# A hybrid layer with routed experts on one core: turned tokens stay on chip, a fifth shared block moves ahead of the experts, and the final sums follow their own scales

## The chip, the core and the metric

The kernel runs on one core of a Trainium2 chip. The metric is the device time of one execution in microseconds (us). The kernel before takes 1023.41 us (median of 3 runs, 1022.49 to 1027.02). The profiled execution, from which every duration below comes, took 1026.7 us; 1023.8 us of it lie between its first and its last instruction (its span).

## The reference

The input is 2 x 2048 tokens of 256 channels, fp32. Two sublayers follow each other, each as x + layernorm(f(layernorm(x))).

```python
# f of the first sublayer: a Mamba-2 scan plus an MLP
residual = hidden_states
hs = _layernorm(hidden_states, ln_w, ln_b)
attn = _mamba2(hs, W_in, dt_bias, A_log, D, norm_w, W_out)
mlp = jax.nn.gelu(hs @ fc1_w + fc1_b, approximate=True) @ fc2_w + fc2_b
return attn + mlp + residual
...
# f of the second: 8 experts, 2 per token, and a shared one for all tokens
logits = xf @ gate_w.T
probs = jax.nn.softmax(logits.astype(jnp.float32), axis=-1)
topk_p, topk_i = jax.lax.top_k(probs, K)
comb = (jax.nn.one_hot(topk_i, E, dtype=jnp.float32) * topk_p[..., None]).sum(axis=1).astype(x.dtype)
h = jax.nn.silu(h1) * h2                      # h1 = xf @ w1.T, h2 = xf @ w2.T, 176 wide
eo = jnp.einsum('eni,eci->enc', h, w3)
y = jnp.einsum('enc,ne->nc', eo, comb).reshape(Bq, Tq, Cq)
sh = jax.nn.silu(xf @ sw1.T) * (xf @ sw2.T) @ sw3.T       # shared expert, 352 wide
return y + sh.reshape(Bq, Tq, Cq)
```

The change touches the second sublayer alone.

## The kernel before

The 4096 tokens are 32 tiles of 128; four tiles are a block (512 tokens), and there are NB = 8 blocks. The engines run programs of their own, in the order in which they are written, and meet at semaphores. `xa` holds all tokens on chip throughout. There are five stages.

1. A loop over the 8 blocks computes the first sublayer (0 to 640 us).
2. Turning. For each block n, VectorE normalizes it (`normed`, L1025) into one of two buffers (`v`, `hs_sh`), from which SyncE stores it to `normed_x` in DRAM (L383), and TensorE transposes it (`turn_block`, L631). ScalarE writes the high half of the result to `fr[n % 2]` (`high_of`, L1346) and VectorE the low half (`low`, L1034); TensorE multiplies the pair with one column group of the shared weights and the router's (`third_part`, L477 to L479), and turns the logits (L654). With only two `fr` buffers, each of 1 MB, SyncE spills blocks 0 to 5 to `turned_x` (`spill`, L379), and `high_of` and `low` of block n wait until block n - 2 has been spilled. The order of the blocks later is 6, 7 (still on chip) and then 0 to 5 (`ORDER`), each reloaded when a buffer is free (`reload`, L392).
3. Routing beside shared blocks. VectorE computes the softmax, the two best experts and the slot of each token (L1075 to L1134), then builds one-hot matrices in four rounds (`one_hots`, L1141 to L1146), which TensorE multiplies (`inverse`, L711) to get for each slot its token (`gidx`, L1167). Between these steps the engines work through HB = 4 shared blocks: `halves(q, m)` on TensorE (up to two products of six matmuls each), `silu_sh` (L1375) on ScalarE, `gate_sh(q, m)` (L1072) on VectorE, `down(q)` (L693) on TensorE, and `store_sh` (L1383), from which SyncE stores `yst` to `shared_y` (L399).
4. Experts. 72 slot tiles: GpSimd gathers 128 token rows from `normed_x` (L1563), TensorE turns and multiplies them with the weights of one expert in `w12_s` and `w3_s`, and GpSimd scatters the result to `routed_y` (L1576). All 8 experts' `w12_s` (2.8 MB) is loaded during the last pass of stage 1 (L368), `w3_s` (1.4 MB) at the start of stage 2 (L373).
5. The last stage. SyncE loads each tile's two routed rows (`yl`, L409) and, for tiles of stage 3's blocks, the shared result (`sl`, L411); buffers for eight tiles (YL = 8). `mix(u)` on VectorE handles the pair of tiles 2u and 2u + 1: L1212 (with `sl`) or L1216 (straight from the PSUM banks that `down` writes), then L1226, then statistics (L1230, L1233). Per group of four tiles GpSimd makes scales (`last_scales`, L1587 to L1590), ScalarE applies them to `acc` (`norm_four`, L1429) and GpSimd adds the result to `xa` (`last_adds`, L1597). From tile 8 on, a mix waits until the sum of the tile 8 places earlier is done (`out_ready`), since it takes over that `acc` buffer. The other four shared blocks run beside this; `SEQ` gives the order of the pairs, and those of blocks computed here stand where `down` has just finished.

GpSimd issues the last stage in this order, so that the sums of a group stand behind the scales of the next:

```python
last_scales(0)
for g in range(1, NT // CH):
    last_scales(g)
    last_adds(g - 1)
last_adds(NT // CH - 1)
```

Of the kernel before, what the change touches and what calls it, by code (L numbers as in the profile page):

```python
# [6 lines left out]
F32 = mybir.dt.float32  # L7
F32R = mybir.dt.float32r
# [78 lines left out]
def build(nc, x, w_in, w_out, fc1, fc2, w12, w3, cst, rows, sel, out):  # L87
# [5 lines left out]
    fr_dram = nc.dram_tensor("turned_x", (NB, P, 2 * KD * TB), F32, kind="Internal").ap()  # L93
# [3 lines left out]
    with ExitStack() as ctx:  # L97
# [98 lines left out]
        w12_s = sb("w12_s", [P, KD, NE * 2 * EI])  # L196
        w12_sh = sb("w12_sh", [P, KD, SH])
# [12 lines left out]
        fr = [sb(f"fr{q}", [P, 2 * KD * TB], F32R)[:].rearrange("p (a k n) -> p a k n", a=2, k=KD) for q in range(2)]  # L210
# [20 lines left out]

        RT = [sr(f"RT{q}", [P, NT * NE])[:] for q in range(8)]
# [36 lines left out]
        s_xn, s_fsp, s_frl = ([sem(f"{n}{b}") for b in range(2)] for n in ("s_xn", "s_fsp", "s_frl"))  # L269
# [57 lines left out]
        ORDER = [NB - 2, NB - 1] + list(range(NB - 2))  # L327
        HB = NB // 2
# [4 lines left out]
        SEQ = [0, 1, 2, 3, 8, 9, 4, 10, 11, 5, 12, 13, 6, 7, 14, 15]  # L333
# [5 lines left out]
        def late_tile(s):  # L339

            return ORDER[late(s) // CH] * CH + late(s) % CH

# [11 lines left out]
        def _(sp):  # L354
# [13 lines left out]
            sp.dma_start(w12_s[:], w12_d[:, :, SH:]).then_inc(s_w12, 16)  # L368
# [1281 lines left out]
```

## Time and profile before

| stage | us from the span's start | length, us | TensorE busy, us | VectorE busy, us |
|---|---|---|---|---|
| 1 first sublayer | 0 to 640 | 640 | 603.7 | 455.0 |
| 2 turning | 640 to 686.4 | 46.4 | 29.4 | 23.9 |
| 3 routing, 4 shared blocks | 686.4 to 746.8 | 60.4 | 56.6 | 48.2 |
| 4 experts | 746.8 to 936 | 189.2 | 186.5 | 55.5 |
| 5 last stage, 4 shared blocks | 936 to 1023.8 | 87.8 | 53.8 | 53.9 |
| whole span | | 1023.8 | 929.9 | 636.6 |
| profiled execution | | 1026.7 | | |

Busy time is the time in which an engine executes instructions. A stage in which no engine is busy all the time is set by waits: the timeline shows in square brackets how long an engine was idle before an instruction and who released it. "issue" there means that the profile shows no releaser. TensorE's granted clock is given as a share of its full 2.4 GHz; at 0.50 it runs at 1.2 GHz.

### The profile page before, as it was taken

The page shows a single profiled execution, that of the slowest core. Times are in us where ns is not written, and L with a number is a line of the kernel's source. Part 1 is how long each engine was busy: PE and PEld are TensorE (multiplying, and loading weights), DVE is VectorE, ACT ScalarE, POOL GpSimd, SP SyncE. Part 2 cuts the span into 40 slices and gives each one's busy share as a digit, 9 for nine tenths or more (in the row PEclk, how much of TensorE's full clock was granted, in tenths as well). Part 3 has the DMA queues.
Part 4 walks back from the last instruction along what each step waited for, and adds up shares of the span by engine and source line. Part 5 has one row for each costly group of instructions (what it writes and reads, how often), then busy time and mean ns, then how long its engine had stood idle before and what let it go on. Part 6 is the DMA issues. An engine that isn't in the chain of part 4 may idle for free. (4 is left out here: it accounts for less than half of the span.)

```text
span 1023.8 us, 15251 instructions
## 1 busy us (share of the span) xinstructions
PE 929.9 (91%) x4588; PEld 700.6 (68%) x4589; DVE 636.6 (62%) x1353; ACT 368.2 (36%) x779; POOL 500.7 (49%) x648
## 2 busy tenths in 40 slices
PE   3899999999999999999999998579899999999870
PEld 2668768668768668678678676458667777777660
DVE  5676776776777677677676676558823232333764
ACT  1623623623623623523613622351133333332321
POOL 1256255355355364364364374101467777773444
PEclk9999999999999999999999999589999999999986
DMA  7300000000000000000000030763243333335862
GB/s 259 103 1 1 0 0 0 0 0 0 0 0 0 0 0 0 0 0 0 0 0 0 0 141 0 254 227 113 81 138 103 102 102 102 102 102 159 288 180 87
DMA packets 37891, 67.74 MB, mean 66 GB/s; under 512 B 4759, under 2 KB 26615, under 8 KB 36079
## 3 DMA queue, kind: packets, MB, share of 16 engines
q1 hardware_dynamic: 27979, 44.04, 12.7%
q0 software_dynamic: 7056, 19.28, 6.0%
q10 hardware_dynamic: 2836, 4.18, 1.2%
q8 instruction: 9, 0.15, 0.1%
q14 instruction: 11, 0.09, 0.0%
HBM read 41.27 MB, written 26.21 MB: 66 GB/s over the span
## 5 line engine op out<-in xcount | busy, mean ns | idle before, releaser
L937 DVE TENSOR_TENSOR_SCAN mid<-X,ident 128x512 f32<-128x512 f32 x64 | 78.3, 1223 | 44.1 <-PE X L557 44.1
L744 PE MATMUL W<-w_s,he_sh 128*128 x300 | 101.4, 460 | 1.7 <-ACT he_sh L1408 1.7
L1563 POOL DMA_INDIRECT xl<-normed_x,gidx x75 | 73.7, 983 | 27.1 <-issue 20.1
L1576 POOL DMA_INDIRECT routed_y<-ob,sidx x72 | 71.1, 988 | 27.6 <-issue 18.9
L477 PE MATMUL W<-split_h,split_w 128*128 128x512 f32 x176 | 77.1, 438 | 3.1 <-ACT split_h L1288 3.1
L1184 DVE TENSOR_TENSOR he_sh<-he_sh,W 128x176 f32<-128x176 f32 x74 | 25.0, 337 | 87.8 <-ACT he_sh L1399 84.3
L744 PEld LDWEIGHTS W<-w_s,he_sh 128*128 128x128 f32 x300 | 56.6, 189 | 22.2 <-issue 2.4
L1330 ACT ACTIVATE ygn<-yg 128x512 f32<-128x512 f32 x32 | 20.2, 630 | 138.2 <-POOL yg L1529 138.2
L478 PE MATMUL W<-split_h,split_w 128*128 128x512 f32 x176 | 69.9, 397 | 0.0
L479 PE MATMUL W<-split_h,split_w 128*128 128x512 f32 x176 | 69.2, 393 | 0.0
L1519 POOL TENSOR_TENSOR S<-S,dec 128x512 f32<-128x512 f32 x32 | 33.3, 1039 | 69.7 <-PE I L572 69.2
L592 PEld LDWEIGHTS Y<-xdt,M 128*128 128x128 f32 x512 | 59.6, 192 | 9.2 <-issue 9.2
L1399 ACT ACTIVATE he_sh<-W 128x176 f32<-128x176 f32 x74 | 23.5, 317 | 117.0 <-PE W L744 117.0
L592 PE MATMUL Y<-xdt,M 128*128 128x128 f32 (+1 forms) x512 | 63.1, 276 | 0.0
L1316 ACT ACTIVATE mid<-W,cs 128x512 f32<-128x512 f32 x64 | 43.1, 686 | 50.2 <-PE W L479 50.1
L1525 POOL TENSOR_TENSOR t<-t,dx 128x512 f32<-128x512 f32 x32 | 41.3, 1292 | 40.1 <-DVE t L997 40.1
L1464 POOL COPY nw<-mvb 128x4 f32<-128x4 f32 x9 | 1.7, 190 | 118.4 <-DVE mvb L830 118.4
L613 PE MATMUL W<-late,mid 128*128 128x256 f32 x256 | 58.7, 382 | 0.0
L613 PE MATMUL O<-late,mid 128*128 128x256 f32 x256 | 57.9, 379 | 0.0
L613 PEld LDWEIGHTS W<-late,mid 128*128 128x128 f32 x256 | 48.0, 190 | 12.3 <-issue 6.1
L613 PEld LDWEIGHTS O<-late,mid 128*128 128x128 f32 x256 | 48.0, 190 | 6.2
L1551 POOL TENSOR_TENSOR val_j<-one_j,val_b 128x1152 bf16<-128x1152 bf16 x4 | 13.1, 3281 | 78.7 <-DVE one_j L1143 78.7
(280 smaller groups left out, 2307.0 us busy)
## 6 DMA issues: line engine op xcount, KB each, us to landing
yl<-routed_y SPq DMA_DIRECT2D x32, 256.0 KB, 3.7
turned_x<-fr SPq DMA_DIRECT2D x6, 1024.0 KB, 6.2
fr<-turned_x SPq DMA_DIRECT2D x6, 1024.0 KB, 4.9
xa<-x SPq DMA_DIRECT2D x9, 512.0 KB, 3.5
out<-xa SPq DMA_DIRECT2D x32, 128.0 KB, 2.1
w_s<-w SPq DMA_DIRECT2D x1, 2816.0 KB, 11.3
normed_x<-v SPq DMA_DIRECT2D x4, 512.0 KB, 6.4
normed_x<-hs_sh SPq DMA_DIRECT2D x4, 512.0 KB, 6.3
```

The lines of the kernel that those rows point to most:

```text
L477: pe.matmul(bk[:, :], a, b, start=(k == 0), stop=False)
L478: pe.matmul(bk[:, :], a_lo, b, start=False, stop=False)
L479: mm = pe.matmul(bk[:, :], a, b_lo, start=False, stop=(k == KD - 1))
L592: mm = pe.matmul(Y[:, lo * HD:(lo + n) * HD], M[:, c % 2, h, :], xdt[:, c % 2, lo * HD:(lo + n) * HD], start=True, stop=True)
L613: mm = pe.matmul(OB[c % 2][:, 0:DM], gT[:, k, c * P:(c + 1) * P], fc2_s[:, k, :], start=(k == 0), stop=False)
L744: mm = pe.matmul(bk[:, 0:w], xT[:, k, :], w12_s[:, k, cols], start=(k == 0), stop=(k == KD - 1))
L937: dve.tensor_tensor_scan(L[:, h, :], X[(h + 1) % 2][:, :], ident4[:, :, :].rearrange("p c t -> p (c t)"), 0.0, ALU.mult, ALU.add).then_inc ...
L1316: act.activation(gT[:, f, :], W[(f + 2) % 3][:, :], ACT.Gelu_apprx_tanh, bias=f1b[:, f:f + 1]).then_inc(gelu_ready, 1)
L1519: pool.tensor_tensor(S[:], S[:], dec[:, c, :].unsqueeze(2).broadcast_to([P, JH, P]), ALU.mult).then_inc(s_scaled, 1)
L1525: pc.link(pool.tensor_tensor(t3[:], t2[:], dx[:], ALU.add))
L1563: pool.indirect_dma_start(xl[:, n % XL, :], None, xn_dram, column(gidx, min(n, SJ - 1))).then_inc(s_g[n % XL], 16)
L1576: pool.indirect_dma_start(yr_dram, column(sidx, n), ob[:, n % 4, :], None).then_inc(s_sc[n % 4], 16)
```

## The change

- `fr` has eight buffers, one for each block. The spills, the reloads and all waits on them are gone, and the shared blocks come in the order 0 to 7.
- The room is found by time sharing: `w12_s`, `xl` and `ob` lie over the `fr` buffers of blocks 0 to 4. So `w12_s` is loaded only when TensorE has finished the halves of block 3, and the first gathers wait for those of block 4. `w3_s` is loaded behind the last store to `normed_x` instead of ahead of the first.
- Five shared blocks (HB = 5) run beside the routing and three in the last stage; the orders of TensorE, VectorE and ScalarE and `SEQ` are rewritten to fit, and one more block passes through `shared_y`.
- In the last stage GpSimd sums a group directly behind its own scales.

```diff
-        fr = [sb(f"fr{q}", [P, 2 * KD * TB], F32R)... for q in range(2)]
+        HB = 5
+        fr = {n: turned(ctx, n) for n in range(HB, NB)}
+        for n in (1, 2, 3, 4, 0):
+            fr[n] = turned(halved, n)
+        halved.close()
+        w12_s = sb("w12_s", [P, KD, NE * 2 * EI])
...
-        ORDER = [NB - 2, NB - 1] + list(range(NB - 2))
-        HB = NB // 2
-        SEQ = [0, 1, 2, 3, 8, 9, 4, 10, 11, 5, 12, 13, 6, 7, 14, 15]
+        SEQ = [0, 1, 2, 10, 11, 3, 12, 13, 4, 5, 14, 15, 6, 7, 8, 9]
...
-            sp.dma_start(w12_s[:], w12_d[:, :, SH:]).then_inc(s_w12, 16)
...
-            sp.dma_start(w3_s[:], w3[SI:, :].rearrange("(k p) n -> p k n", p=EK)).then_inc(s_w3, 16)
...
             for n in range(NB):
                 sp.wait_ge(vf_ready, 4 * n + 4)
                 sp.dma_start(xn_d[:, n * CH:(n + 1) * CH, :], vv[n % 2][:]).then_inc(s_xn[n % 2], 16)
-                if 1 <= n < NB - 1:
-                    spill(n - 1)
+            sp.dma_start(w3_s[:], w3[SI:, :].rearrange("(k p) n -> p k n", p=EK)).then_inc(s_w3, 16)
             for q in range(HB):
-                reload(q + 2)
+                if q == 3:
+                    sp.wait_ge(h2_done, 3 * 4)
+                    sp.dma_start(w12_s[:], w12_d[:, :, SH:]).then_inc(s_w12, 16)
...
-                if s == 0:
-                    reload(NB - 2)
-                if s == 2 * HB:
-                    reload(NB - 1)
...
             def low(n):
-                if n >= 2:
-                    dve.wait_ge(g3_done, n - 1)
-                    dve.wait_ge(s_fsp[n % 2], 16 * (n // 2))
...
             def high_of(n):
-                if n >= 2:
-                    act.wait_ge(g3_done, n - 1)
-                    act.wait_ge(s_fsp[n % 2], 16 * (n // 2))
...
             halves(2, 2)
+            halves(3, 0)
             inverse(1)
-            halves(3, 0)
             down(2)
+            halves(3, 1)
+            halves(3, 2)
             inverse(2)
-            halves(3, 1)
+            halves(4, 0)
+            down(3)
+            halves(4, 1)
+            halves(4, 2)
             inverse(3)
-            halves(3, 2)
-            down(3)
+            down(4)
...
             pool.wait_ge(gidx_ready, 1)
+            pool.wait_ge(h2_done, 3 * HB)
...
-            last_scales(0)
-            for g in range(1, NT // CH):
+            for g in range(NT // CH):
                 last_scales(g)
-                last_adds(g - 1)
-            last_adds(NT // CH - 1)
+                last_adds(g)
```

SyncE's queue in stages 2 and 3, before. `w_s` stands for `w12_s` and `w3_s`, `hs_sh` for the second of the two buffers of normalized tokens.

```order
14 L368 DMA w_s<-w 128x2x2816
...
17 L373 DMA w_s<-w 88x16x256
18 L383 DMA normed_x<-v 128x4x256
19 L383 DMA normed_x<-hs_sh 128x4x256
20 L379 DMA turned_x<-fr 128x2048
...
31 L383 DMA normed_x<-hs_sh 128x4x256
32 L392 DMA fr<-turned_x 128x2048
33 L399 DMA shared_y<-yst 128x2x256 x2
```

And the same queue in the changed kernel:

```order
16 L383 DMA normed_x<-v 128x4x256
17 L383 DMA normed_x<-hs_sh 128x4x256
...
23 L383 DMA normed_x<-hs_sh 128x4x256
24 L384 DMA w_s<-w 88x16x256
25 L393 DMA shared_y<-yst 128x2x256 x6
26 L389 DMA w_s<-w 128x2x2816
27 L393 DMA shared_y<-yst 128x2x256 x4
```

The weights of the experts now stand behind the stores of the tokens (`w3_s`) and behind the sixth of ten stores of shared results (`w12_s`); nothing of `turned_x` is left.

GpSimd in the last stage, before: scales of groups 0 and 1 (`r`), the four sums of group 0 (`xa`), scales of group 2, sums of group 1.

```order
241 L1587 TENSOR_SCALAR r<-mv 128x4
...
245 L1587 TENSOR_SCALAR r<-mv 128x4
246 L1588 TENSOR_TENSOR r<-r,nhalf 128x4
247 L1589 TENSOR_TENSOR r<-mv,r 128x4
248 L1590 TENSOR_SCALAR r<-r 128x4
249 L1597 TENSOR_TENSOR xa<-xa,acc 128x256 x4
250 L1587 TENSOR_SCALAR r<-mv 128x4
```

And in the changed kernel:

```order
241 L1569 TENSOR_SCALAR r<-mv 128x4
242 L1570 TENSOR_TENSOR r<-r,nhalf 128x4
243 L1571 TENSOR_TENSOR r<-mv,r 128x4
244 L1572 TENSOR_SCALAR r<-r 128x4
245 L1579 TENSOR_TENSOR xa<-xa,acc 128x256 x4
246 L1569 TENSOR_SCALAR r<-mv 128x4
```

The sums of each group moved ahead of the next group's scales, so they no longer wait for that group's mixes; instead GpSimd stands at them until ScalarE has scaled the group's own tiles.

## Rows read from the trace of the kernel before

**Rows 1.** The page, busy time of each engine with its share of the span.
```profile
PE 929.9 (91%) x4588; PEld 700.6 (68%) x4589; DVE 636.6 (62%) x1353; ACT 368.2 (36%) x779; POOL 500.7 (49%) x648
```
**Rows 2.** Windows: stretch, length, busy us per engine (count), clock, DMA share, GB/s.
```profile
640.00:657.70 17.70, 6.74 (x22) 4.72 (x22) 7.19 (x21) 6.13 (x8) 2.77 (x3) 0.50 0.71 201
657.70:671.00 13.30, 13.15 (x67) 10.09 (x68) 10.25 (x25) 6.69 (x12) 0.00 (x0) 0.78 0.99 380
671.00:686.40 15.40, 9.48 (x56) 6.45 (x54) 6.46 (x19) 8.17 (x15) 0.00 (x0) 0.93 0.64 240
...
686.40:746.80 60.40, 56.55 (x285) 45.92 (x285) 48.23 (x78) 10.81 (x17) 17.86 (x8) 0.96 0.28 102
746.80:936.00 189.20, 186.45 (x888) 139.96 (x887) 55.51 (x146) 66.42 (x224) 139.97 (x144) 1.00 0.33 102
936.00:1023.80 87.80, 53.80 (x215) 42.27 (x213) 53.92 (x140) 20.92 (x40) 35.88 (x65) 0.83 0.59 193
```
**Rows 3.** Timeline of stage 2, VectorE and SyncE: start, us, instruction, [idle before].
```profile
642.67 3.44 SPq L383 DMA_DIRECT2D normed_x<-v  x1
656.35 1.38 DVE L1025 TENSOR_SCALAR v<-xa,mvf_all,rsf_all 128x256 f32<-128x256 f32 x4 [10.44 <-issue]
```
**Rows 4.** The page, DMA issues: operation, count, KB each, us to landing.
```profile
xa<-x SPq DMA_DIRECT2D x9, 512.0 KB, 3.5
w_s<-w SPq DMA_DIRECT2D x1, 2816.0 KB, 11.3
normed_x<-v SPq DMA_DIRECT2D x4, 512.0 KB, 6.4
```
**Rows 5.** Timeline of stage 2, TensorE and ScalarE.
```profile
657.79 1.97 PE L631 MATMUL X<-cs,v 128*128 128x128 f32 x8 [8.92 <-DVE v L1025]
668.66 1.09 PE L631 MATMUL W<-cs,hs_sh 128*128 128x128 f32 x8
673.20 1.09 ACT L1346 ACTIVATE fr<-W 128x512 fp32r<-128x512 f32 x2 [3.33 <-DMA turned_x<-fr]
```
**Rows 6.** Timeline of stage 3, TensorE and its weight loads.
```profile
705.53 0.19 PEld L477 LDWEIGHTS X<-fr,wsh 128*128 128x128 f32 x1
...
706.94 0.16 PEld L477 LDWEIGHTS X<-fr,wsh 128*96 128x96 f32 x1
...
744.22 2.76 PE L693 MATMUL Y<-w_sh,he_sh 128*128 128x256 f32 x12
```
**Rows 7.** Timeline of the last stage, VectorE.
```profile
940.78 0.48 DVE L1212 SCALAR_TENSOR_TENSOR acc<-yl,cw,sl 128x256 f32<-128x256 f32 x1 [1.68 <-DMA sl<-shared_y]
...
957.66 0.48 DVE L1216 SCALAR_TENSOR_TENSOR acc<-yl,cw,O 128x256 f32<-128x256 f32 x1 [2.71 <-issue]
...
967.80 1.73 DVE L1212 SCALAR_TENSOR_TENSOR acc<-yl,cw,sl 128x256 f32<-128x256 f32 x2 [2.15 <-POOL xa L1597]
...
972.53 0.88 DVE L1226 SCALAR_TENSOR_TENSOR acc<-yl,cw,acc 128x256 f32<-128x256 f32 x2
...
1011.93 0.25 DVE L1233 BATCH_NORM_AGGREGATE mv<-st 128x2 f32<-128x6 f32 x2
```
**Rows 8.** Waits from 936 us on: who waited for whom, us in total, times, longest.
```profile
DVE acc L1216 <- issue: 9.7, 4, 2.7
...
DVE acc L1212 <- POOL xa L1597: 4.9, 2, 2.7
```
**Rows 9.** Groups by form from 936 us on: shapes, count, busy, mean ns, idle before.
```profile
L1072 DVE TENSOR_TENSOR he_sh<-hs_sh,X 128x512 f32<-128x512 f32 x4 | 2.6, 652 | 0.0
```
**Rows 10.** Timeline of the last stage, GpSimd.
```profile
956.84 2.81 POOL L1597 TENSOR_TENSOR xa<-xa,acc 128x256 f32<-128x256 f32 x4
...
1014.07 5.48 POOL L1597 TENSOR_TENSOR xa<-xa,acc 128x256 f32<-128x256 f32 x8
```
**Rows 11.** Windows of the last stage, columns as in rows 2.
```profile
940.00:950.00 10.00, 8.82 (x40) 6.90 (x39) 7.40 (x21) 1.01 (x2) 0.71 (x2) 1.00 1.01 347
...
990.00:1000.00 10.00, 7.70 (x23) 6.33 (x24) 7.18 (x18) 2.07 (x4) 4.69 (x8) 0.66 0.55 162
```

More of the change, by code:

```diff
@@ L194, in build @@
         first_part.close()
-        w12_s = sb("w12_s", [P, KD, NE * 2 * EI])
-        w12_sh = sb("w12_sh", [P, KD, SH])
+        with nc.sbuf_tensor("w12_sh", [P, KD, SH], F32) as w12_sh:
+            pass
+        yst = sb("yst", [P, 2, 2 * DM])
         rsm = sb("rsm", [P, 4, NT])
@@ L268, in build @@
         s_wsh = sem("s_wsh")
-        s_xn, s_fsp, s_frl = ([sem(f"{n}{b}") for b in range(2)] for n in ("s_xn", "s_fsp", "s_frl"))
+        s_xn = [sem(f"s_xn{b}") for b in range(2)]
         s_out = sem("s_out")
@@ L339, in late_tile @@
         def late_tile(s):
-            return ORDER[late(s) // CH] * CH + late(s) % CH
+            return late(s)
         def from_store(s):
@@ L671, in halves @@
                     pe.wait_ge(lgt_ready, NB)
-                if q >= 2 and m == 0:
-                    pe.wait_ge(s_frl[q % 2], 16 * (q // 2))
                 if m < SM - 1:
@@ L807, in _ @@
             pe.wait_ge(silu_ready, SJ + 2)
-            halves(4, 0)
-            halves(4, 1)
-            halves(4, 2)
+            for m in range(SM):
+                halves(HB, m)
             for q in range(HB + 1, NB):
@@ L1070, in gate_sh @@
                     dve.wait_ge(w3_done, 2 * ((u - 4) // 3 + 1))
-                half = hs_sh[:, m, :] if m < SM - 1 else hs3[:, ORDER[q], :]
+                half = hs_sh[:, m, :] if m < SM - 1 else hs3[:, q, :]
                 dve.tensor_tensor(he_sh[0:rows_of(m), u % 4, :], half, H2[m][0:rows_of(m), :], ALU.mult).then_inc(hes_ready, 1)
@@ L1155, in _ @@
             gate_sh(2, 1)
-            one_hots(2)
             gate_sh(2, 2)
             gate_sh(3, 0)
+            one_hots(2)
+            gate_sh(3, 1)
+            gate_sh(3, 2)
             one_hots(3)
-            gate_sh(3, 1)
+            gate_sh(4, 0)
+            gate_sh(4, 1)
             dve.wait_ge(inv_done, 2 * NT // KT1)
@@ L1243, in _ @@
             mix(4)
-            gate_sh(5, 1)
-            gate_sh(5, 2)
+            gate_sh(6, 1)
+            gate_sh(6, 2)
             mix(5)
-            gate_sh(6, 0)
+            gate_sh(7, 0)
             mix(6)
             mix(7)
-            gate_sh(6, 1)
-            gate_sh(6, 2)
-            mix(8)
-            gate_sh(7, 0)
-            mix(9)
-            mix(10)
             gate_sh(7, 1)
             gate_sh(7, 2)
-            for u in range(11, NT // 2):
+            for u in range(8, NT // 2):
                 mix(u)
@@ L1371, in silu_sh @@
                     for stored in s_xn:
-                        act.wait_ge(stored, 16 * HB)
+                        act.wait_ge(stored, 16 * (NB // 2))
                 if q >= 1:
@@ L1395, in _ @@
             silu_sh(3, 1)
+            silu_sh(4, 0)
+            store_sh(3)
+            silu_sh(4, 1)
             def silu(a, n):
@@ L1410, in _ @@
             take_x(0, 1)
-            store_sh(3)
+            store_sh(HB - 1)
             silu(0, 1)
@@ L1430, in norm_four @@
                                    scale=r5[:, g % 2, 1, u:u + 1]).then_inc(nrm_ready, 1)
-            silu_sh(4, 0)
-            silu_sh(4, 1)
             silu_sh(5, 0)
+            silu_sh(5, 1)
+            silu_sh(6, 0)
             norm_four(0)
-            silu_sh(5, 1)
+            silu_sh(6, 1)
             norm_four(1)
-            silu_sh(6, 0)
+            silu_sh(7, 0)
             norm_four(2)
-            silu_sh(6, 1)
-            norm_four(3)
-            silu_sh(7, 0)
-            norm_four(4)
             silu_sh(7, 1)
-            for g in range(5, NT // CH):
+            for g in range(3, NT // CH):
                 norm_four(g)
@@ L1565, in _ @@
             for stored in s_xn:
-                pool.wait_ge(stored, 16 * HB)
+                pool.wait_ge(stored, 16 * (NB // 2))
             pool.wait_ge(gidx_ready, 1)
+            pool.wait_ge(h2_done, 3 * HB)
             for n in range(XL):
```

43 lines of the change are left out of this document (17 added, 26 removed).

## The prediction, on record before the result was known

> **What bounds the kernel now.** I read the busy line of the page first: TensorE is busy for 91% of the span and no other engine for more than 62% [rows 1]. Then windows over the five stages, since a mean hides where that bound gives way [rows 2]: TensorE fills the expert stage (186.45 of 189.2 us) and, nearly, routing (56.55 of 60.4), but only 29.4 of 46.4 us of turning and 53.8 of the last 87.8. The change leaves the first and the expert stage alone. So I read timelines of the other three, and the waits of the last one.
>
> In turning, TensorE stands for 8.92 us until VectorE has normalized block 2, and VectorE for 10.44 us with no releaser shown [rows 3, 5]. The code names it: the buffer of block 0 must have been stored to DRAM first. That store was issued at 642.67, behind 1.4 MB of `w3_s`; its issue alone took 3.44 us [rows 3]. From 671 on TensorE idles for 5.9 of 15.4 us [rows 2], and ScalarE waits 3.33 us for a spill [rows 5].
>
> In the last stage neither TensorE nor VectorE is full. VectorE's mixes wait in turn for something: 9.7 us marked "issue" and 4.9 us for GpSimd's sums [rows 8]. Both are `out_ready`. GpSimd sums group g only behind the scales of group g + 1, which wait until that group is mixed, so VectorE has nothing it may mix for some 2.7 us after each second group [rows 7]: mixes, scales and sums take turns.
>
> **Turning.** (1) Without `w3_s` ahead of it, the store of block 0 (512 KB) should land between 3.5 us (the load of the same size, `xa`) and 6.4 us (the median of these stores today) [rows 4] after 642.67, so at 646.2 to 649.1; I take 647.3. Normalizing takes 1.38 us [rows 3], so block 2 can be turned at 648.7, about when TensorE has finished its work on block 0. Today that is 657.79 [rows 5]. Gain 8.9 us; with a landing at 649.1, 7.3 us. (2) From there on the spill waits go. Of the 5.9 us idle after 671 I keep 1.4 us for the logits' own tail: gain 4.5 us (between 3 and 5.9). What is late next is TensorE itself: two turns and products of a block at full clock follow each other in some 3 us, and two stores per pair of buffers allow (1.38 + 6.4) / 2 = 3.9 us per block at worst, which would cost 1 to 2 of those 4.5 us. (3) The granted clock is 0.50 until 657.7 and 0.78 in the mean of the next 13.3 us, in which TensorE is busy for 13.15; turning one block takes 1.97 us at 0.50 and 1.09 us at full clock [rows 2, 5]. A stage with fewer gaps should rise earlier and not fall again before the shared blocks. At most the slow pieces on either side of the stage's busy part save 4.8 us, and at worst the clock stays at 0.50 throughout: the 22.6 us of busy time after 657.7 would become some 33. I take 2.4 us, half of the best. Sum for turning: 8.9 + 4.5 + 2.4 = 15.8 us.
>
> `w3_s` is now needed only at the first `down`, some 10 us after the last store of tokens, against 11.3 us that twice its size takes [rows 4]: hidden.
>
> **The fifth block beside routing.** Six matmuls of 512 columns take 706.94 - 705.53 = 1.41 us and half of a `down` 2.7 us [rows 6]. A block has five such groups: 5 x 1.41 + 2 x 2.7 = 12.45 us. TensorE is idle for 3.85 us of this stage [rows 2]. Of that about 0.75 us is filled, since blocks now stand where it waited for the one-hot rounds; the wait before the last `down` stays, because its third gate still stands behind the computation of `gidx` on VectorE. Cost 11.7 us, all on the path, as TensorE is the bound. The ends are 10 us (nearly all idle time filled) and 14 us (the rounds, which now stand behind three more gates, become late).
>
> `w12_s` was loaded in the shadow of the first sublayer. Now it is issued when the halves of block 3 are done, and TensorE has yet to do two inverse rounds (some 1.2 us each by their share of the stage, an estimate), five groups of block 4 (7.05), two `down` (10.8) and the last wait: over 20 us, against 11.3 us for the load [rows 4]. Hidden with 9 us to spare; the store of block 3's result queues behind it, and nobody waits for that before the fifth `down` is drained. The gathers' added wait is met before `gidx` exists. Price 0.
>
> **The last stage.** VectorE mixes from 940.78 to 1012.1 us, 71.3 us [rows 7]. With each group summed directly behind its scales, the sums run while VectorE mixes the next group; about 2 us of scales, half a microsecond of ScalarE and four sums (2.81) [rows 10] fit into two pairs of mixes of over 2.6 us each. So the 9.7 + 4.9 = 14.6 us of idle time go [rows 8]. One block less takes three gates of 0.65 us off VectorE [rows 9]: 1.9 us. TensorE's three blocks, 37 us from 935, are done before the mixes that need them come up, so it is not late next; VectorE's own 55 us of work are.
>
> The overlap has a price. Two L1212 beside the sums of GpSimd take 1.73 us, where two L1226 of the same size alone take 0.88; L1216 at 957.66, in the middle of the sums that start at 956.84, takes 0.48 as ever [rows 7, 10]. The Trainium skill, SBUF — State Buffer, section Who interferes with whom, has the rule: a VectorE instruction with both inputs in SBUF contends with a GpSimd one that reads SBUF, and the one that comes second stands still until the other has ended, while one with a single SBUF input is untouched. The trace agrees; L1216 reads PSUM. This rule speaks against the change, which lays all sums but the last group's beside mixes. Today a meeting costs some 0.6 us (L1216 first) or 1.2 us (L1212 first) per group, over six groups 4.7 us; seven groups at a mean of 0.9 make 6.3: 1.6 us more. The bounds are -4.7 (no meetings) and +13.4 (the rival below). Mixing gains 14.6 + 1.9 - 1.6 = 14.9 us.
>
> The end: after the last mix GpSimd now has four sums to do and not eight, half of 5.48 us [rows 10], but starts half a microsecond later, behind ScalarE. Gain 2.1 us. Last stage together: 17.0 us.
>
> The queue must feed this: 32 loads of 256 KB, 20 of 128 KB and 32 stores of 128 KB are 15.2 MB, and two reloads of 1 MB are gone. At 347 GB/s (DMA share 1.01) that takes 43.8 us; at 162 GB/s for a share of 0.55, so 295 for a full one [rows 11], 51.5 us, of the 59 between the first load and the last mix. Tight, but loads run eight tiles ahead. I put nothing down; up to 5 us if it falls behind.
>
> **Sum.** -15.8 + 11.7 - 17.0 = -21.1 us. On the profiled execution's 1026.7 us this gives 1005.6. The median of the runs before is 1023.41, 0.3% less than the profiled one; 21.1 us off it are 1002.3. I predict 1002 us.
>
> **Rivals.**
> A, sums block the mixes: every one of the 28 sums laid beside mixes holds VectorE for its full 0.70 us, 19.7 us instead of 6.3. For it speaks L1212's doubling; against it, that statistics and L1216 do not stretch, and make up half of a mix. 1002.3 + 13.4 = 1015.7.
> B, the queue becomes the bound of the last stage: the six pairs with `sl` after the middle move 1 MB each, 3.5 us at 295 GB/s, against 2.65 of mixing, of which eight tiles' lead gives back little: +5, so 1007. For it: share 1.01 early on; against it: two reloads gone.
> C, turning stays slow: the stores land 6.4 us after issue and the clock stays at 0.50 to the end of the stage, so that of 15.8 us about 6 remain. 1012. For it, the clock of 0.50 for the first 17.7 us; against it, its rise once TensorE had 13.15 busy us of 13.3 [rows 2].
> D, slower than before: `w12_s` lands late. It has no cover but the fifth block, and TensorE starts no expert without it. It decides from 23 us after its issue on; to end over 5 us above the time before, it must take 23 + 21.1 + 5 = 49 us, over four times the 11.3 shown. At 50 us: 1029.4. Only a blocked queue would do that: SyncE takes `w12_s` up only when TensorE has finished a block and could be held by a store whose data are late. I see none.
>
> **Chances.** Forecast 0.76, A 0.09, B 0.07, C 0.05, D 0.03. The first four lie below 1018, by more than 0.5% (5 us, about what a measurement can tell here) faster than before; I move 0.03 from them to no change, since several could meet. Faster 0.94, same 0.03, slower 0.03. The forecast's own bounds together are 991 to 1018; leaving out no more than two in ten, from 992 to 1014.
>
> **What would show it.** No `turned_x` and no wait of VectorE beyond 2 us in turning, with the stage ending near 671 us; clock 1.00 at the first shared block. Routing as long as TensorE's work, some 70 us, with its first expert tile about 4 us earlier than now. No wait for `w12_s`. The same 189 us of experts. In the last stage no idle VectorE before L1207 or L1203 for GpSimd, but L1203 and L1217 of up to 1 us each beside sums. The prediction is wrong if VectorE waits for DMA in the last stage, if L1217 is stretched throughout, or if TensorE waits for the one-hot rounds.

## The result, and the profile after

The changed kernel takes 997.97 us (median of 4 runs, 997.29 to 998.79) beside 1024.93 us (4 runs, 1022.49 to 1027.02) of the kernel before: ratio 0.9741, 95% interval 0.9723 to 0.9759. The forecast was 1002 us. The profiled execution took 997.61 us, its span is 995.8 us, 28.0 us shorter than that of the profile before. By the medians the change is 27.0 us: the profiled execution before (1026.7 us) was one of its slower ones.

The changed kernel's busy line [rows 1]:

```profile
PE 917.2 (92%) x4588; PEld 692.8 (70%) x4589; DVE 636.5 (64%) x1353; ACT 369.9 (37%) x781; POOL 504.3 (51%) x648
```

Its windows by stage (columns as in rows 2): turning up to the turn of block 2, turning behind it, routing, experts, last stage; then ten microseconds near the end.

```profile
639.40:647.00 7.60, 5.30 (x22) 4.13 (x23) 7.47 (x21) 4.95 (x6) 2.77 (x3) 0.64 0.54 185
647.00:667.40 20.40, 19.09 (x124) 14.16 (x123) 16.38 (x42) 16.42 (x29) 0.00 (x0) 1.00 0.60 188
667.40:736.20 68.80, 66.14 (x339) 54.45 (x339) 48.18 (x81) 13.34 (x21) 17.76 (x8) 1.00 0.27 89
736.20:925.60 189.40, 186.92 (x891) 140.37 (x889) 55.56 (x146) 66.33 (x224) 140.14 (x144) 1.00 0.31 102
925.60:995.80 70.20, 36.30 (x159) 28.74 (x157) 54.02 (x137) 19.85 (x38) 39.71 (x64) 0.81 0.69 219
...
970.00:980.00 10.00, 0.00 (x0) 0.00 (x0) 9.79 (x25) 2.91 (x6) 8.09 (x13) 0.50 0.90 303
```

Behind 647 TensorE is busy for 19.09 of 20.4 us at full clock; before, from 657.7 on, it was busy for 22.63 of 28.7 us, 9.48 of them in the last 15.4 [rows 2]. In the ten microseconds shown of the last stage VectorE is full (9.79 of 10 us). The timeline of turning, VectorE, SyncE and TensorE:

```profile
639.43 1.38 DVE L1016 TENSOR_SCALAR v<-xa,mvf_all,rsf_all 128x256 f32<-128x256 f32 x4 [0.32 <-DVE stf L963]
...
645.50 1.38 DVE L1016 TENSOR_SCALAR v<-xa,mvf_all,rsf_all 128x256 f32<-128x256 f32 x4
...
641.76 0.43 SPq L383 DMA_DIRECT2D normed_x<-v  x1
...
647.03 1.04 PE L621 MATMUL X<-cs,v 128*128 128x128 f32 x8
```

and the DMA issues from 635 to 745 us (KB each, median us to landing):

```profile
w_s<-w SPq DMA_DIRECT2D x1, 2816.0 KB, 10.6
...
normed_x<-v SPq DMA_DIRECT2D x4, 512.0 KB, 3.2
normed_x<-hs_sh SPq DMA_DIRECT2D x4, 512.0 KB, 3.2
```

The store of block 0 is issued in 0.43 us, not 3.44, and these stores land after 3.2 us, not 6.4 [rows 3, 4]. Block 2 is normalized at 645.50 without a wait of its own, where VectorE had idled 10.44 us [rows 3], and turned at 647.03, not 657.79 [rows 5].

The last stage, VectorE and GpSimd [rows 7, 10]:

```profile
930.34 0.48 DVE L1203 SCALAR_TENSOR_TENSOR acc<-yl,cw,sl 128x256 f32<-128x256 f32 x1 [2.16 <-DMA sl<-shared_y]
932.16 0.48 DVE L1203 SCALAR_TENSOR_TENSOR acc<-yl,cw,sl 128x256 f32<-128x256 f32 x1 [1.34 <-DMA sl<-shared_y]
...
942.35 1.64 DVE L1217 SCALAR_TENSOR_TENSOR acc<-yl,cw,acc 128x256 f32<-128x256 f32 x2
...
948.63 1.78 DVE L1203 SCALAR_TENSOR_TENSOR acc<-yl,cw,sl 128x256 f32<-128x256 f32 x2
...
985.88 0.25 DVE L1224 BATCH_NORM_AGGREGATE mv<-st 128x2 f32<-128x6 f32 x2
```

```profile
941.38 3.21 POOL L1579 TENSOR_TENSOR xa<-xa,acc 128x256 f32<-128x256 f32 x4 [0.72 <-ACT acc L1414]
...
947.66 3.33 POOL L1579 TENSOR_TENSOR xa<-xa,acc 128x256 f32<-128x256 f32 x4 [0.72 <-ACT acc L1414]
```

No mix waits for GpSimd any more [rows 8]. VectorE's only wait here for something outside the computation is 3.5 us for DMA at the first two tiles. Where a mix with both inputs on chip meets a group's sums, it is stretched (L1217 1.64 us for two at 942.35, beside the sums of 941.38; 0.88 alone).

All runs, cut at the same five events. Turning: first normalized block to the copy of the logits. Routing: to the first expert tile on TensorE. Experts: to the first mix. Mixing: to the end of the last statistics. Tail: to the end of the span. All in us, one profiled execution each.

| kernel | starts | turning | routing | experts | mixing | tail | median | ratio to before (95%) |
|---|---|---|---|---|---|---|---|---|
| before | 639.9 | 46.7 | 60.2 | 194.0 | 71.4 | 11.6 | 1024.93 | 1 |
| after | 639.4 | 28.1 | 68.7 | 194.1 | 55.8 | 9.7 | 997.97 | 0.9741 (0.9723 to 0.9759) |
| e1 | 638.0 | 47.1 | 58.2 | 193.6 | 61.1 | 9.7 | 1009.59 | 0.9850 (0.9814 to 0.9887) |
| e2 | 639.8 | 38.8 | 60.2 | 193.6 | 71.4 | 11.6 | 1014.95 | 0.9886 (0.9855 to 0.9916) |
| e3 | 640.7 | 29.7 | 68.7 | 194.3 | 69.3 | 11.6 | 1016.01 | 0.9896 (0.9865 to 0.9927) |
| e4 | 639.5 | 28.1 | 68.7 | 194.3 | 48.8 | 8.5 | 990.72 | 0.9657 (0.9622 to 0.9691) |
| e5 | 640.5 | 29.6 | 58.2 | 193.8 | 61.4 | 9.7 | 992.03 | 0.9679 (0.9646 to 0.9712) |
| e6 | 639.3 | 31.7 | 71.7 | 194.0 | 55.3 | 9.7 | 1003.45 | 0.9802 (0.9765 to 0.9840) |
| e7 | 638.1 | 45.9 | 58.2 | 193.7 | 71.4 | 11.6 | 1023.10 | 0.9981 (0.9965 to 0.9998) |
| e8 | 641.0 | 29.8 | 69.8 | 194.7 | 55.2 | 9.7 | 998.42 | 0.9746 (0.9712 to 0.9780) |
| e9 | 638.1 | 28.2 | 58.2 | 193.9 | 58.0 | 9.7 | 989.81 | 0.9659 (0.9636 to 0.9682) |
| e10 | 639.5 | 28.0 | 58.2 | 193.3 | 57.2 | 9.7 | 987.90 | 0.9645 (0.9623 to 0.9668) |
| e11 | 639.9 | 29.2 | 58.2 | 193.1 | 57.3 | 9.7 | 989.28 | 0.9650 (0.9627 to 0.9673) |

Before to after: -0.4 (start), -18.6, +8.5, +0.1, -15.6, -2.0 us, together -28.0 us.

The ratios compare each kernel with runs of the kernel before from the same round (medians of 1024.2 to 1026.9 us, single runs of 1020.6 to 1028.7 at a mean granted clock of 0.966 to 0.976). The stage columns rest on one profile each.

### The profile page after: what moved, and what is told of

It is laid out like the page before. It is cut to its first block, busy times and chain, and to the rows that moved or that the text cites. A ratio compares the mean times of both kernels' runs of the same rounds, so it can differ in the third digit from the quotient of the medians.

```text
span 995.8 us, 15220 instructions
## 1 busy us (share of the span) xinstructions
PE 917.2 (92%) x4588; PEld 692.8 (70%) x4589; DVE 636.5 (64%) x1353; ACT 369.9 (37%) x781; POOL 504.3 (51%) x648
## 4 chain that ended last, share of the span: by engine, by line
PE 76%; DVE 14%; issue 3%; ACT 2%; DMA 2%; POOL 1%; DVEq 0%; SPq 0%; POOLq 0%
PE W L736 9%; PE W L467 7%; PE Y L582 6%; PE W L603 6%; PE O L603 6%; PE W L468 5%; PE W L469 5%; PE Y L789 3%; PE O L789 3%; PE I L562 3%; PE W L454 3%; PE X L547 2%; DVE acc L1217 2%; PE X L569 2%; ACT ynT L1308 2%
## 5 line engine op out<-in xcount | busy, mean ns | idle before, releaser
L468 PE MATMUL W<-split_h,split_w 128*128 128x512 f32 x176 | 69.8, 397 | 0.0
L603 PEld LDWEIGHTS W<-late,mid 128*128 128x128 f32 x256 | 48.0, 190 | 12.3 <-issue 6.1
L467 PEld LDWEIGHTS W<-split_h,split_w 128*128 128x128 f32 x176 | 33.3, 189 | 21.7 <-issue 16.4
## 6 DMA issues: line engine op xcount, KB each, us to landing
w_s<-w SPq DMA_DIRECT2D x1, 2816.0 KB, 10.6
```

Of the source, the lines that this page charges most:

```text
L467: pe.matmul(bk[:, :], a, b, start=(k == 0), stop=False)
L468: pe.matmul(bk[:, :], a_lo, b, start=False, stop=False)
L603: mm = pe.matmul(OB[c % 2][:, 0:DM], gT[:, k, c * P:(c + 1) * P], fc2_s[:, k, :], start=(k == 0), stop=False)
```

## The experiments

**e1, the new order of sums alone.**

```diff
-            last_scales(0)
-            for g in range(1, NT // CH):
+            for g in range(NT // CH):
                 last_scales(g)
-                last_adds(g - 1)
-            last_adds(NT // CH - 1)
+                last_adds(g)
```

> The kernel before with one edit: each group of four tiles is summed directly behind its own scales. Theory of the prediction: VectorE's 14.6 us of idle time in the last stage go, meetings of mixes with sums cost 1.6 to 3 us more, the tail is 2.1 us shorter: 13.5 to 15 us faster than before (ratio 0.985 to 0.987). Rival: with four shared blocks still in the stage, TensorE's 49 us of block work and its waits for mixes become the bound, and no more than half of it, 7 us, is gained (0.993).

Mixing fell by 10.3 us, not by the 13.0 of the prediction's terms (14.6 of waits less 1.6 of meetings); with the tail (2.0) the stage gives 12.3 us. The whole kernel is 1.5% faster (15 us, interval 12 to 19), inside the 13.5 to 15 expected, but its stages do not bear out the way: turning and routing, whose code is that of the kernel before, took 105.3 us in this profile and 106.9 in the profile before. The waits of the last stage, TensorE's and VectorE's:

```profile
PE O L693 <- DVE acc L1216: 4.9, 2, 2.5
PE O L693 <- DVE he_sh L1072: 1.3, 1, 1.3
```

```profile
DVE he_sh L1072 <- PE X L479: 3.9, 3, 2.1
DVE acc L1212 <- DMA sl<-shared_y: 3.5, 2, 1.8
```

The waits for GpSimd are gone, and 3.9 us of waits for TensorE have come: its `down` waits until VectorE has emptied `O`, and VectorE's gates wait for the halves behind that `down`.

**e2, `w3_s` loaded later, alone.**

```diff
-            sp.dma_start(w3_s[:], ...).then_inc(s_w3, 16)     # ahead of the token stores
...
+            sp.dma_start(w3_s[:], ...).then_inc(s_w3, 16)     # behind the last of them
```

> The kernel before with one edit: the load of w3_s (1.4 MB) is issued behind the last store of tokens and not ahead of the first. Theory of the prediction: VectorE's wait for the store of block 0 shrinks by some 9 us and that is gained, since the spills' waits come after it: 7 to 9 us faster (0.991 to 0.993). Rival: store and spills are bound by what they move together, the wait comes back as longer waits for spills, and no more than 3 us remain (0.997).

Turning fell by 7.9 of the 18.6 us; block 2 was normalized at 645.78. So the queue was what the first wait was made of. (The median fell by 1.1%, more than these 7.9 us; this profile is of the slowest of the kernel's four runs, 1017.55 us.) The clock term did not come with it: with the spills still there TensorE was busy for only 9.04 of 14 us between 657 and 671, and the granted clock was 0.61 from 671 to 686.

**e3, the changed kernel with the old order of sums.**

```diff
-            for g in range(NT // CH):
+            last_scales(0)
+            for g in range(1, NT // CH):
                 last_scales(g)
-                last_adds(g)
+                last_adds(g - 1)
+            last_adds(NT // CH - 1)
```

> The changed kernel with one edit undone: the sums of a group stand behind the scales of the next group again. Theory of the prediction: the idle time before mixes comes back, 14.6 us less 1 to 3 us of meetings, and the tail of eight sums: 13 to 16 us slower than the changed kernel (about 1012 us, ratio to before 0.987 to 0.990). Rival: with one block less in the last stage VectorE has slack and half of it is hidden: 7 us slower (1005, 0.981).

Waits of VectorE in the last stage:

```profile
DVE acc L1203 <- POOL xa L1579: 7.0, 3, 2.7
DVE acc L1207 <- issue: 5.4, 2, 2.7
...
DVE acc L1207 <- POOL xa L1579: 2.8, 4, 2.1
```

These 15.2 us came back, mixing was 13.5 us longer than in the changed kernel, the tail 2.0 us. With three blocks at the end the sums are worth 13.5 us, with four (e1) 10.3.

**e4, sums of one column.** The other 255 columns are left out, so the output is incomplete; the orders and the waits stay.

```diff
-                    pool.tensor_tensor(xa[:, t, :], xa[:, t, :], acc[:, s % YL, :], ALU.add)...
+                    pool.tensor_tensor(xa[:, t, 0:1], xa[:, t, 0:1], acc[:, s % YL, 0:1], ALU.add)...
```

> The changed kernel, whose last sums add one column of 256 (the output lacks the other 255): the same order and waits, almost no GpSimd work beside the mixes. In the trace of the changed kernel the stretched mixes add up to 7.4 us over undisturbed ones. Theory: the meetings cost that: mixing takes 48.4 us and not 55.8, and the last four sums after it save 1.5 us more: 8 to 9.5 us faster than the changed kernel (about 989, ratio to before 0.965). Rival, the queue: VectorE then waits for loads (59 us of transfers at the worst rate against 48 of mixing), and no more than 4 us are gained (994, 0.970).

Groups by form in the last stage, of the changed kernel and then of e4:

```profile
L1217 DVE SCALAR_TENSOR_TENSOR acc<-yl,cw,acc 128x256 f32<-128x256 f32 x32 | 18.9, 631 | 0.6
L1203 DVE SCALAR_TENSOR_TENSOR acc<-yl,cw,sl 128x256 f32<-128x256 f32 x20 | 11.4, 604 | 3.5 <-DMA sl<-shared_y 3.5
L1207 DVE SCALAR_TENSOR_TENSOR acc<-yl,cw,O 128x256 f32<-128x256 f32 x6 | 2.5, 466 | 0.0
```

```profile
L1217 DVE SCALAR_TENSOR_TENSOR acc<-yl,cw,acc 128x256 f32<-128x256 f32 x32 | 14.1, 482 | 0.6
L1203 DVE SCALAR_TENSOR_TENSOR acc<-yl,cw,sl 128x256 f32<-128x256 f32 x20 | 8.7, 471 | 3.4 <-DMA sl<-shared_y 3.4
```

The two forms with both inputs on chip get 4.8 + 2.7 = 7.5 us back, and mixing 7.0. That is the whole price of the overlap on VectorE, less a new wait of 0.7 us for TensorE; L1207, which reads PSUM, is at 466 ns with the sums and at 465 without. The mixes ran closer together and still waited only 3.4 us for DMA: the queue has room (rival B falls).

**e5, four blocks beside routing, four at the end, everything else as changed.**

```diff
-        HB = 5
+        HB = 4
-        SEQ = [0, 1, 2, 10, 11, 3, 12, 13, 4, 5, 14, 15, 6, 7, 8, 9]
+        SEQ = [0, 1, 2, 3, 8, 9, 4, 10, 11, 5, 12, 13, 6, 7, 14, 15]
...
-                if q == 3:
-                    sp.wait_ge(h2_done, 3 * 4)
+                if q == 2:
+                    sp.wait_ge(h2_done, 3 * 3)
```

`inverse`, `halves`, `gate_sh` and `mix` stand in the order of the kernel before, and some small buffers (`ob`, `RC`, `grid`) lie elsewhere.

> The kernel after the change, but with four shared blocks beside routing and four at the end, as before the change; turned tokens still stay on chip and the sums stand behind their scales. Question: what the fifth block costs beside routing and gives back at the end. By the prediction's terms: routing 11.7 us shorter, last stage 1.9 us of gates longer, so 9.8 us faster than the changed kernel, about 988 us. Rival, from the run of the new order of sums alone: there, with four blocks at the end, mixing took 61.1 us against 55.8 us of the changed kernel, since VectorE waited for TensorE (3.9 us) besides the gates; routing at an equal clock is 10.6 us shorter. So about 5 us faster than the changed kernel, about 993 us, ratio to the kernel before about 0.969, with waits of VectorE for PE in the last stage.

Routing in e5, and VectorE's waits in its last stage:

```profile
670.10:728.30 58.20, 54.33 (x284) 44.22 (x285) 48.06 (x78) 10.87 (x17) 17.80 (x8) 1.00 0.29 95
```

```profile
DVE he_sh L1057 <- PE X L470: 4.0, 3, 2.1
DVE acc L1197 <- DMA sl<-shared_y: 3.6, 2, 2.0
```

Routing took 10.6 us less: 66.14 - 54.33 = 11.8 us of TensorE's work, of which the fifth block had hidden 1.2 in idle time (e5 waits 1.3 us for a one-hot round from GpSimd, the changed kernel does not). Mixing took 5.6 us more. So five blocks beside routing cost 10.6 us and give back 5.6: the changed kernel is the slower of the two, by 0.6% of the time before, and their intervals lie apart.

**e6, the spills back, with nobody waiting for them in turning.**

```diff
                 sp.dma_start(xn_d[:, n * CH:(n + 1) * CH, :], vv[n % 2][:]).then_inc(s_xn[n % 2], 16)
+                if 1 <= n < NB - 1:
+                    sp.wait_ge(fhi_ready, 2 * n)
+                    sp.wait_ge(flo_ready, 2 * n)
+                    sp.dma_start(fr_dram[n - 1], ...).then_inc(s_fsp, 16)
```

Behind turning, the load of `w12_s`, the first one-hot round and the first gather wait until the spills have landed; in the trace no engine stands for that.

> The kernel after the change, but the turned tokens of blocks 0 to 5 are also stored to DRAM (6 MB in all, read by nobody), behind the token stores on SyncE's queue; no engine waits for a buffer because of them in turning. Question: are the spills' cost the waits for buffers, or the traffic and the queue? Theory waits: all 4.5 us of the term come from the waits for buffers, so turning stays within 1 us of the changed kernel's 27.8 us; 998 to 999 us. Theory traffic: token stores queue behind spills of 1 MB (3.5 us each at 295 GB/s), land some 7 us after issue instead of 3.2 us, and turning runs at about 3.9 us a block instead of 2.75: 4 to 6 us more, 1002 to 1004 us, and TensorE's clock may fall below 1.00 inside turning.

A window of its turning, and DMA issues from 635 to 745 us:

```profile
658.00:664.00 6.00, 4.58 (x28) 2.98 (x26) 3.53 (x9) 3.35 (x7) 0.00 (x0) 1.00 1.04 416
```

```profile
turned_x<-fr SPq DMA_DIRECT2D x6, 1024.0 KB, 7.0
...
normed_x<-v SPq DMA_DIRECT2D x4, 512.0 KB, 5.1
normed_x<-hs_sh SPq DMA_DIRECT2D x4, 512.0 KB, 6.0
```

The DMA share is full (1.04, 416 GB/s), the token stores land after 5.1 to 6.0 us instead of 3.2, and turning is 3.6 us longer although no buffer of turned tokens was waited for. SyncE's own waits for the data of the spills are not the cause: from block 2 on it issued every token store within 0.05 us of the end of its normalizing (646.91 for one that ended at 646.88). Routing is 3.0 us longer too. `w3_s`, behind all this, makes the first `down` wait 1.1 us. The other 1.9 us are TensorE's: its same instructions took longer, most of them (1.6) in the last `down`. Here are the first halves of that `down`, of the changed kernel and then of e6:

```profile
730.96 2.87 PE L681 MATMUL O<-w_sh,he_sh 128*128 128x256 f32 x12 [2.66 <-DVE he_sh L1060]
```

```profile
735.78 4.49 PE L688 MATMUL O<-w_sh,he_sh 128*128 128x256 f32 x12 [2.65 <-DVE he_sh L1067]
```

Behind the same wait the granted clock stayed at 1.00 in the first and fell to 0.71 and 0.50 from 736 to 740 in the second, with a DMA share of 0.00 from 732 to 738. That part is not shown to be the spills' doing. The median is 5.5 us above the changed kernel's, within what the theory of traffic had; 3.6 + 1.1 = 4.7 us of it are seen as traffic: the spills cost what they do to the token stores and `w3_s` behind them, even when nobody waits for their buffers.

**e7, the kernel before with dummy matmuls in TensorE's waits.**

```diff
+            def warm(k):
+                for _ in range(k):
+                    pe.matmul(O[:, :], cs[:, C_ID:C_ID + P], cs[:, 0:512], start=True, stop=True)
...
+                warm({5: 2, 6: 1, 7: 2}.get(n, 0))
                 third_part(n)
+                warm(6 if n == 0 else 0)
```

> The kernel before, with dummy fp32 matmuls whose results nobody reads in the places where TensorE waits in turning (6 behind the products of block 0, and 2, 1, 2 before those of blocks 5, 6 and 7). Question: the size of the clock term alone. The prediction took 2.4 us, half of the best 4.8. If the comparison's reading holds (the clock gives nearly all of 4.8 us back), the time from the start of turning to the first expert tile falls from 106.95 us by 3.5 to 5 us and the kernel is 4 to 5 us faster than before. If the prediction's half is right: about 2.4 us. If the clock rises no earlier, or the dummies delay what waits behind them: 0 to +3 us.

```profile
646.00:650.00 4.00, 4.00 (x11) 1.78 (x10) 0.00 (x0) 1.02 (x2) 0.00 (x0) 1.00 0.93 227
650.00:654.00 4.00, 0.95 (x3) 0.12 (x1) 0.00 (x0) 0.00 (x0) 0.00 (x0) 0.94 0.88 272
654.00:658.00 4.00, 2.48 (x10) 2.34 (x11) 3.87 (x10) 0.19 (x1) 0.00 (x0) 0.50 0.83 322
```

The windows show the clock at 1.00 beside the dummies, and at 0.50 again behind the 4.58 us in which TensorE still waited for block 2. Turning and routing together fell by 2.9 us against the profile before, but only by 1.2 against e1's profile of the same code, and the time by 0.2%. It does not bound the clock's share worked out below: the wait that lost the clock again was still there.

**e8, `w12_s` issued one block later.**

```diff
-                if q == 3:
-                    sp.wait_ge(h2_done, 3 * 4)
+                if q == 4:
+                    sp.wait_ge(h2_done, 3 * 5)
```

> The kernel after the change, but the load of w12_s is issued when the halves of block 4 are done instead of block 3. Question: is the cover of this load as the prediction had it (needed over 20 us after issue, lands after 11.3 us, 9 us to spare)? By the changed kernel's trace it was issued at 714.1, landed 10.6 us later and was needed at 736.3: 11.6 us to spare. Issued near 727.2 it lands near 738, so TensorE should wait 1.5 to 2.5 us for it and the kernel be 2 us slower than after (about 1000 us). If the load is slower beside the gathers (rival D in small): 14 us or more to land, 5 us or more slower. If the first tiles wait for something else already: no change.

TensorE's weight loads waited for it:

```profile
PEld I L705 <- DMA w_s<-w: 1.3, 1, 1.3
```

It was issued at 730.54 and landed after 9.7 us, at 740.2; the first expert tile began at 740.57, routing was 1.1 us longer, and the median the same within its interval. So the load became late at about this point: the changed kernel, which issued it at 714.10 and had it at 724.7 for a first use at 736.3, had 11.6 us to spare.

**e9, e5 with the mixes in another order.**

```diff
-        SEQ = [0, 1, 2, 3, 8, 9, 4, 10, 11, 5, 12, 13, 6, 7, 14, 15]
+        SEQ = [0, 1, 2, 8, 9, 3, 10, 11, 4, 12, 13, 5, 6, 7, 14, 15]
```

The gates of blocks 5 to 7 moved with the pairs.

> As e5 (four shared blocks beside routing, four at the end, turned tokens on chip, new sums), with another order of the mixes: the tiles that come straight from block 4's, 5's and 6's down are mixed one or two pairs earlier (order of pairs 0, 1, 2, 8, 9, 3, 10, 11, 4, 12, 13, 5, 6, 7, 14, 15), and the gates moved accordingly. Question: why did four blocks at the end cost 5.6 us of mixing where the prediction's term was 1.9 us? In e5 TensorE waits 4.9 us before two down for VectorE to empty O (mixes of the block before), and VectorE then waits 4.0 us for TensorE's halves. Theory circle: this order of mixes makes both wait, so with the products taken early the 4.0 us go; mixing 61.4 becomes 57.4 us, 988 us in all (ratio about 0.964). Rival, TensorE bound: four blocks are 50 us of TensorE anyway and the last mixes wait for it in any order; the waits move to the last gates and nothing is won (992 us, 0.968).

TensorE's waits in the last stage, and VectorE's at the end of it:

```profile
PE O L682 <- DVE he_sh L1057: 3.8, 2, 2.6
```

```profile
959.57 0.69 DVE L1057 TENSOR_TENSOR he_sh<-hs_sh,X 128x512 f32<-128x512 f32 x1 [1.79 <-issue]
```

TensorE no longer waits for the mixes that empty `O`, and of VectorE's 4.0 us one wait of 1.8 us is left, for which the profile shows no releaser. Mixing fell from 61.4 to 58.0 us; the median fell by 2.2 us, inside both intervals. Beside this order the fifth block is worth 58.0 - 55.8 = 2.2 us at the end, close to its three gates (1.9).

**e10, and the first `sl` loads ahead of the last scatter.**

```diff
...
+            sp.wait_ge(eid_ready, 1)
+            for s in range(YL):
+                if from_store(s):
+                    sp.dma_start(sl[:, s, :], ys_d[:, late_tile(s), :]).then_inc(s_yl[s], 16)
             for landed in s_sc:
                 sp.wait_ge(landed, 16 * (SJ // 4))
...
```

> As e9, and the first loads of the shared results (sl, six tiles of 128 KB) are issued during the expert stage and not behind the last scatter. Question: what are the 3.5 us that VectorE waits for DMA at the first two mixes? Theory loads: the second tile's wait (2.0 us in e5) is the queue of eight pairs of loads, of which six leave it, so 1.5 to 2.5 us faster than e9. Rival, the last scatter: the first yl load cannot start before the scatters landed, and TensorE's first down of the stage, not the first mixes, sets the pace afterwards; 0 to 0.5 us.

```profile
918.94 0.48 DVE L1201 SCALAR_TENSOR_TENSOR acc<-yl,cw,sl 128x256 f32<-128x256 f32 x1 [1.11 <-DMA yl<-routed_y]
919.63 0.48 DVE L1201 SCALAR_TENSOR_TENSOR acc<-yl,cw,sl 128x256 f32<-128x256 f32 x1 [0.21 <-DMA yl<-routed_y]
```

The second tile waits 0.21 us where it waited 1.7 in e9 and 2.0 in e5, and from the first expert tile to the last statistics 1.4 us are saved, just under the 1.5 to 2.5 expected; a new wait of 0.5 us for TensorE gives part back. By the ratios the time is 0.14% less than e9's, inside both intervals. It is the fastest kernel of this study, 1% under the changed one.

**e11, TensorE kept busy at the start of turning.**

```diff
+            for _ in range(6):
+                pe.matmul(Y[:, :], cs[:, C_ID:C_ID + P], cs[:, 0:512], start=True, stop=True)
             turn_block(0)
```

> As e10, with six dummy fp32 matmuls of 512 columns (results read by nobody) in the 5.88 us in which TensorE waits for the first normalized block at the start of turning. Question: how much of the time of turning is the clock, which falls to 0.50 in this wait and rose 1.6 us earlier or later from run to run (27.0 to 28.1 or 29.7 us from the first normalized block to the logits' copy)? At full clock six dummies take 5.3 us and end before the block is ready. Theory clock: it stays at 1.00, turning two blocks takes 2 x 0.88 us less, their eighteen products up to 1 us less, and this stretch shrinks to 25.5 to 26.5 us; 1.5 to 2.5 us faster than e10, about 986 us. Rival: VectorE is what turning follows there (it is busy for 7.47 of the 7.6 us after the first normalized block), so a faster TensorE only waits for it: less than 0.7 us; or the dummies, slower at a fallen clock, end after the block is ready: 0 to +1 us.

Timeline of TensorE and windows:

```profile
641.31 1.09 PE L626 MATMUL X<-cs,v 128*128 128x128 f32 x8 [0.73 <-DVE v L1019]
643.23 1.09 PE L626 MATMUL W<-cs,hs_sh 128*128 128x128 f32 x8 [0.82 <-DVE hs_sh L1019]
646.02 0.72 PE L472 MATMUL W<-fr,wsh 128*104 128x512 f32 x1 [1.70 <-DVE fr L1025]
```

```profile
644.00:646.00 2.00, 0.32 (x3) 0.09 (x2) 1.95 (x4) 1.98 (x3) 0.77 (x1) 0.95 1.06 371
646.00:648.00 2.00, 1.98 (x5) 1.45 (x6) 2.00 (x6) 0.31 (x1) 0.00 (x0) 0.50 0.33 114
```

The theory of a shorter turning fell. The first two blocks were turned in 1.09 us instead of 1.97, and TensorE stood for 1.70 us until VectorE had written the low half; the products began when they would have anyway. After these waits the granted clock fell to 0.50 for block 0's products, which in e10 ran at full clock. Turning took 29.2 us, not 28.0, and the median is 0.14% longer, inside both intervals. Block 2 was turned 8.8 us after the first normalized block, 7.6 in e10; e3, e5 and e8, without dummies, have 8.8 as well, so it is not shown that the dummies cost this.

## Why the prediction was right, and which of its terms were not

**Store and queue (-8.9): right, measured -10.3.** (The prediction's own numbers, 657.79 - 648.7, give 9.1.) From the first normalized block to the turn of block 2: 17.9 us before, 7.6 after. The store landed after 3.2 us, under the bound taken from `xa` (3.5), at 645.0, before VectorE had finished what stands ahead of block 2; its own chain set 645.50. e2 shows that the queue alone did it.

**Spill waits (-4.5): right in size.** TensorE's idle time behind the turn of block 2 fell from 6.07 to 1.31 us, 4.8. But e6 shows them to be traffic in the main: with no wait for a buffer, 3.6 us come back.

**The clock (-2.4): mis-sized.** By the profile before, this is the term that was furthest off: "half of the best 4.8". Behind the turn of block 2 TensorE's busy time fell from 22.63 to 19.09 us, 3.5, and another 2.05 us in routing, where the profile before entered at a clock of 0.51 (its routing took 60.2 us, e5's with the same work 58.2). Together 5.6 us. But part of that is not the change. e1 has the program of the kernel before up to the last stage, and its profile entered routing at full clock (1.00 from 686.4 to 691). The first products of routing, before and in e1:

```profile
687.87 0.63 PE L477 MATMUL W<-fr,wsh 128*128 128x512 f32 x1
```

```profile
687.08 0.40 PE L477 MATMUL W<-fr,wsh 128*128 128x512 f32 x1
```

Its routing took 58.2 us, so the 2.05 us are a difference between two profiles of one program; from the first normalized block to the first expert tile the two differ by 1.7 us. Against e1's profile the store and queue are worth 10.8 us, the idle time 4.3, and TensorE's busy time behind the turn of block 2 fell by 3.9 us and in routing by nothing. So the clock's term is 3.9 to 5.6 us by the profile taken for comparison, for a forecast of 2.4, and that it passed the 4.8 which the prediction called the most is not shown. Turning and the clock: -20.7 us by the profile before, -19.0 by e1's, for a forecast of -15.8. No run isolates the clock, and whether all of these 3.9 us are the clock stays open.

**Fifth block (+11.7): nearly right, +10.6.** Work 11.8 (forecast 12.45), filled idle time 1.2 (0.75). The prediction had the wait before the last `down` stay; the kernel before had two such waits of 1.3 and 1.2 us, the changed one has a single one of 2.7. `w12_s`: over 9 us to spare, measured 11.6; rival D falls.

**Last stage (-17.0): right as a sum (-17.6), and its terms hold in one order only.** Mixing by sums and blocks: 71.4 (old, four), 61.1 (new, four, e1), 69.3 (old, three, e3), 55.8 (new, three). Taken as block first, then sums, the steps are -2.1 and -13.5, as the prediction had them (-1.9, -13.0). Taken the other way they are -10.3 and -5.3. "TensorE's three blocks are done before the mixes come up" was true for three; with four and the old order of mixes TensorE is late as soon as GpSimd is not. The prediction priced the block in a stage that had still its old slack, and so did not see that moving it was only the second-best answer: e9 gets 3.4 of the same 5.6 us by reordering mixes, and keeps the 10.6 us of routing.

**Meetings (6.3, 1.6 more than before): 7.5, 2.8 more.** Rival A (19.7) falls. The Trainium skill, SBUF — State Buffer, section Who interferes with whom, is right here about who meets: two SBUF inputs are stretched, L1207 and the statistics are not. Rival A counted the full 0.70 us for each of 28 sums; e4 measures 0.27 us for each. In the changed kernel's trace 25 of the 28 sums do overlap a mix with two inputs on chip, but only 18 such mixes are stretched, to 0.89 us in the mean where e4 has 0.48: 0.41 us for each stretched mix. The sums beside them are stretched in turn, to as much as 0.93 us, where the last four, beside no mix, take 0.72.

**Rivals.** B, the queue: share 0.90 and 303 GB/s with VectorE 9.79 of 10 us busy, and e4. C: clock 1.00 from 647 on. A and D above. (D's 1029.4 should be 1029.3.) Of its signs one missed by much: the first expert tile came 10.6 us earlier than before, not some 4. The 3.5 us of waits for DMA at the first two tiles of the last stage are not the sign of failure that it named; before the change they were 3.4.

The sum, -21.1 forecast and -28.0 measured on the spans, is off by 1.4 (store), 3.2 (clock), 0.3 (idle), 1.1 (block), 0.6 (last stage) and 0.4 us (start), all the same way. Of these, 1.7 us are the profile before, as e1's shows. By the medians the change is 27.0 us, 5.9 more than forecast; that the time itself was missed by only 4.3 us (1002.3 for 998.0) is partly luck, since with a fourth run the median before moved up by 1.5 us, from 1023.41 to 1024.93.

## What to carry to other kernels

When an edit frees the engine that everybody waits for, price the other edits in the stage as it will then be: here, with the sums out of the way, VectorE waited for TensorE's last four blocks, and what the prediction booked as three gates (1.9 us) was worth 5.6 us, or 2.2 beside another order of mixes. A transfer that nobody waits for still has a price, if it stands in a full queue ahead of stores that free buffers. Before work is moved from one stage to another to relieve it, try the order inside the stage; and weigh the move by itself, since a good total can hide a part that costs. And before a difference between two profiles is put down to the change, compare a stretch whose code is the same in both.

## What the hardware showed that was not expected

Turning with unchanged code took 28.0 to 28.2 us in four runs (after, e4, e9, e10) and 29.6 to 29.8 us in three (e3, e5, e8). Two windows, of the changed kernel and of e5, whose first block was normalized 1.1 us later:

```profile
647.00:652.00 5.00, 4.84 (x32) 3.73 (x32) 5.00 (x13) 4.36 (x8) 0.00 (x0) 1.00 0.60 210
```

```profile
647.00:652.00 5.00, 5.00 (x19) 3.83 (x19) 4.07 (x11) 3.05 (x5) 0.00 (x0) 0.63 0.51 177
```

The granted clock rose before block 0's products in the first (0.39 us each) and behind them in the second (0.63 us each), though the engines had done the same since the first normalized block: the products began 6.1 us after it in both. The Trainium skill, TensorE: Matmul & The Clock Gate, section Part 1: The HAM clock gate (the "warmup" mystery), notes that one kernel's count of slow matmuls differs from run to run; the traces agree, and the difference here is some 1.6 us. A difference of that size between two single profiles says nothing on an edit.

Keeping TensorE busy through a wait gained nothing (e11): the clock was 1.00 up to 644 and 0.95 in the next 2 us, with 0.32 of them busy, and was at 0.50 behind them, for block 0's products.
